# A shifted-window attention block with an MLP: turning the MLP's data in 32x32 blocks on VectorE, and other places for the norms in the steps

**Profile.** The page is one execution under the profiler, slowest core; times in us unless marked ns, Lnnn a source line. Parts: engine busy times, 40 slices in busy tenths (PEclk is TensorE's granted clock), DMA queues, the critical chain, the costliest instruction groups (busy, mean ns, idle before and its releaser), DMA issues.

```text
span 242.8 us, 8095 instructions
## 1 busy us (share of the span) xinstructions
PE 213.5 (88%) x3344; PEld 121.5 (50%) x3344; DVE 166.4 (69%) x268; ACT 148.4 (61%) x219; POOL 110.2 (45%) x77
## 2 busy tenths in 40 slices
PE   0176489899999999999999999999999999988983
PEld 0143233465565556655665665566556655533331
DVE  5856546575886879687868785777676666557553
ACT  8362235666774777576667766766545665597660
POOL 6636982164309841891388068520801430403500
PEclk9999657999999999999999999999999999999998
DMA  6828635545504632263264035304610000001222
GB/s 196 224 67 255 183 126 180 176 136 178 155 7 155 196 99 74 84 188 109 90 185 125 10 123 165 113 9 156 199 49 1 4 5 5 3 0 43 96 107 102
DMA packets 25495, 26.57 MB, mean 109 GB/s; under 512 B 3744, under 2 KB 22944, under 8 KB 25344
## 3 DMA queue, kind: packets, MB, share of 16 engines
q1 hardware_dynamic: 24356, 25.08, 32.9%
q10 hardware_dynamic: 1104, 0.99, 1.5%
HBM read 17.01 MB, written 8.78 MB: 106 GB/s over the span
## 4 chain that ended last, share of the span: by engine, by line
issue 35%; PE 34%; POOL 19%; DVE 4%; ACT 3%; DMA 2%; ACTq 1%; POOLq 0%; DVEq 0%
PE pav L856 5%; POOL rstd L341 5%; PE ps L823 5%; POOL parts L355 4%; POOL xc L333 4%; PE ps L836 3%; PE ps L791 3%; PE ps L873 2%; POOL yn L348 2%; PE pch L935 2%; POOL X L361 2%; PE pav L887 2%; PE pch L923 2%; ACT prob L653 2%; PE ps L809 2%
## 5 line engine op out<-in xcount | busy, mean ns | idle before, releaser
L454 DVE TENSOR_REDUCE negm<-ps 128x8 f32<-128x1024 f32 x64 | 78.0, 1221 | 29.2 <-PE ps L809 28.9
L653 ACT ACTIVATE prob<-ps 128x1024 f32<-128x1024 f32 x64 | 65.4, 1022 | 28.8 <-PE ps L836 28.8
L341 POOL TENSOR_TENSOR rstd<-var,neghalf 128x16 f32<-128x16 f32 x16 | 47.0, 2936 | 73.5 <-DVE var L425 73.4
L823 PE MATMUL ps<-rel_j,id_b 96*32 96x512 bf16 x512 | 40.1, 387 | 2.3 <-ACT prob L653 2.3
L856 PE MATMUL pav<-prob,va 128*32 128x128 f32 x1024 | 41.2, 279 | 0.0
L856 PEld LDWEIGHTS pav<-prob,va 128*32 128x32 f32 x1024 | 24.1, 109 | 13.1 <-issue 6.3
L809 PE MATMUL ps<-k_rows,q_rows 64*128 64x128 bf16 x512 | 25.9, 223 | 4.1 <-DMA k_rows<-slots 4.0
L791 PE MATMUL ps<-rel_i,ident_b 64*64 64x512 bf16 x256 | 27.2, 415 | 0.2 <-DVE negm L454 0.2
L836 PE MATMUL ps<-q_rows,k_rows 64*128 64x128 bf16 x512 | 25.6, 220 | 0.1
L355 POOL TENSOR_TENSOR parts<-rest,parts 128x512 bf16<-128x512 f32 x16 | 18.5, 1159 | 15.2 <-ACT parts L637 15.2
L648 ACT ACTIVATE m_hi<-pq 16x128 bf16<-16x128 f32 x32 | 8.4, 264 | 25.7 <-PE pq L779 25.7
(11 more groups left out here) (108 smaller groups left out, 308.3 us busy)
## 6 DMA issues: line engine op xcount, KB each, us to landing
slots<-parts SPq DMA_DIRECT2D x24, 256.0 KB, 2.5
q_rows<-slots SPq DMA_DIRECT2D x42, 128.0 KB
k_rows<-slots SPq DMA_DIRECT2D x42, 128.0 KB
X<-x_tok SPq DMA_DIRECT2D x8, 256.0 KB, 3.7
y_tok<-res SPq DMA_DIRECT2D x7, 256.0 KB, 2.0
q_rows<-slots SPq DMA_DIRECT2D x12, 64.0 KB, 2.4
k_rows<-slots ACTq DMA_DIRECT2D x12, 64.0 KB, 2.5
q_rows<-m_hi SPq DMA_DIRECT2D x32, 4.0 KB
```

Of the source, the lines that this page charges most:

```text
L341: pool.tensor_tensor(rstd[:, i, :], var[:, i, :], neghalf[:], ALU.pow).then_inc(rstd_done[i], 1)
L454: dve.tensor_reduce(dst, first_home(j)[:].rearrange("p (a u n) -> p a u n", u=2, n=TOK), AX.X, ALU.max, negate=True).then_inc(max_done, 1)
L653: act.activation(prob[:, j % NPROB, :], ps2[:], ACT.Exp).then_inc(exp_done, 1)
L823: pe.matmul(ps2[32 * c:32 * (c + 1), 512 * e:512 * (e + 1)], id3_b[0:96, :], rel_j[0:96, c, e].unsqueeze(2).to_broadcast([96, 2, 2, TOK]), ...
```

**Timings so far.**

- median of 3 runs (lowest to highest): 244.12 us (243.93 to 245.58)
- the profiled execution: time, span: 244.59 us, 242.8 us
- TensorE (PE) busy: 213.5 us, 88%
- VectorE (DVE) busy: 166.4 us, 69%
- ScalarE (ACT) busy: 148.4 us, 61%
- GpSimd (POOL) busy: 110.2 us, 45%

**Reference program.**

```python
y = _layernorm(x, g1, b1)
y = jnp.roll(y, (-2, -2), axis=(1, 2))            # then 128 windows of 128 tokens
qkv = xw @ qkv_w + qkv_b
attn = softmax(q * SCALE @ k.T + bias + mask)     # 4 heads, 128 x 128 for each window
o = (attn @ v) @ proj_w + proj_b
x = x + roll_back(o)
z = _layernorm(x, g2, b2)
z = gelu(z @ fc1_w + fc1_b) @ fc2_w + fc2_b       # 32 -> 128 -> 32 channels
return x + z
```

**Patch.** The transposes between tokens and channels on both sides of the MLP become block transposes of 32x32 on VectorE, one instruction for an image: since an image has 32 channels to a window, a 32x32 block holds all channels of 32 tokens of one window. `yT2` is written from `yn` directly (`channels_second`), and the output of fc2 goes from PSUM to the tile `m_tok` (`mlp_tokens`), which is added to `X`. The bias of fc2, now one value for each column, is added to `X` by GpSimd ahead of that (`add_mlp_bias`). The output of fc2 alternates between two PSUM tiles. In the steps, the parts of the two norms, the remainders and the middle parts stand at other steps or in another order, fc1 of image 0 stands behind the scores of its step instead of ahead of them, and the last products of the attention are reordered against fc1 and fc2.

```diff
         def mlp_home(m, lo):
-            return pav if m < B - 1 else (Q1 if lo else Q0)
-
-        def out_home(lo):
-            return pav if lo else pch
+            return (pav, pch)[m % 2] if m < B - 1 else (Q1 if lo else Q0)
+
...
-                after(pool, yTp_done[i], seq)
+                if i == 1 and seq:
+                    after(pool, yT2_done, seq - 1)
+                else:
+                    after(pool, yTp_done[i], seq)
...
+            def add_mlp_bias(m):
+                pool.wait_ge(xc_done[1], m + 2)
+                pool.tensor_tensor(per_window(img(m)), per_window(img(m)),
+                                   P("fc2b").unsqueeze(1).to_broadcast([128, WPI, C]), ALU.add).then_inc(xmb_done, 1)
 
...
                 if s == 0 and 0 <= b - 2 < B - 2:
                     scale(second_norm(b - 2))
-                if s == 2 and b < B:
-                    add_proj_bias(b)
-                if s == 2 and b + 3 < B:
+                if s == 1 and 0 <= b - 2 < B - 2:
+                    add_mlp_bias(b - 2)
+                if s == 1 and b + 3 < B:
                     center(first_norm(b + 3), b + 3)
                 if s == 2 and n < B:
                     low_part(n, 0)
-                if s == 4 and b + 3 < B:
+                if s == 2 and b < B:
+                    add_proj_bias(b)
+                if s == 4 and 0 <= b - 1 < B - 2:
+                    center(second_norm(b - 1), b - 1)
+                if s == 4 and n < B:
+                    low_part(n, 1)
+                if s == 5 and b + 3 < B:
                     power(first_norm(b + 3))
-                if s == 5 and n < B:
-                    low_part(n, 1)
-                if s == 5 and 0 <= b - 1 < B - 2:
-                    center(second_norm(b - 1), b - 1)
-                if s == 6 and b + 3 < B:
                     scale(first_norm(b + 3))
                 if s == 7 and 0 <= b - 1 < B:
                     power(second_norm(b - 1))
+                if p == PAIRS:
+                    add_mlp_bias(B - 2)
...
+            add_mlp_bias(B - 1)
...
-            def mlp_out(m, lo=0, hi=512):
+            def mlp_tokens(m, lo=0, hi=512):
                 dve.wait_ge(fc2_done, m + 1 + lo // 256)
-                after(dve, mlp_done, m)
-                dve.tensor_scalar(mT2[:, lo:hi], mlp_home(m, lo)[:, lo:hi], P("fc2b"), None, ALU.add).then_inc(mT2_done, 1)
+                after(dve, res_done, m)
+                dve.transpose(m_tok[:, lo:hi], mlp_home(m, lo)[:, lo:hi]).then_inc(mtok_done, 1)
 
             def add_residual(m, lo=0, hi=512):
-                dve.wait_ge(mlp_done, m + 1 + lo // 256)
+                dve.wait_ge(mtok_done, m + 1 + lo // 256)
+                dve.wait_ge(xmb_done, m + 1)
                 after(dve, d_out[m % 2], 16 * (m // 2))
-                dve.tensor_tensor(res[:, m % 2, lo:hi], out_home(lo)[:, lo:hi], img(m)[:, lo:hi], ALU.add).then_inc(res_done, 1)
-
-            def copy_yT2(m, src):
+                dve.tensor_tensor(res[:, m % 2, lo:hi], m_tok[:, lo:hi], img(m)[:, lo:hi], ALU.add).then_inc(res_done, 1)
+
+            def channels_second(m):
                 i, seq = second_norm(m)
-                dve.wait_ge(yTp_done[i], seq + 1)
-                dve.tensor_copy(yT2[:, m, :], src).then_inc(yT2_done, 1)
+                dve.wait_ge(yn_done[i], seq + 1)
+                dve.transpose(yT2[:, m, :], yn[:, i, :]).then_inc(yT2_done, 1)
...
-                if s == 1 and 3 <= b + 3 < B:
+                if s == 0 and 3 <= b + 3 < B:
                     dve.wait_ge(d_x[b + 3], 16)
                     means(first_norm(b + 3), b + 3)
                 if p % 4 == 2 and 0 <= (p - 6) // 4 < OCTETS:
                     normalize((p - 6) // 4)
-                if p >= 0 and n < B and s in (1, 4):
-                    remainder(n, s // 4, (Q1, Q0)[s // 4])
+                if p >= 0 and n < B and s in (1, 3):
+                    remainder(n, s // 2, (Q1, Q0)[s // 2])
+                if s == 6 and 0 <= b - 2 < B - 2:
+                    channels_second(b - 2)
...
-            copy_yT2(B - 2, ps2[:, 0:512])
+            channels_second(B - 2)
             copy_oT(OCTETS - 1)
             normalize(OCTETS - 1)
-            mlp_out(0)
             copy_onT(OCTETS - 1)
+            mlp_tokens(0)
             add_attention(OCTETS - 1)
             dve.wait_ge(x2_done, OCTETS)
             means(second_norm(B - 1), B - 1)
             center(second_norm(B - 1), B - 1)
-            mlp_out(1)
             add_residual(0)
+            mlp_tokens(1)
             variances(second_norm(B - 1))
             add_residual(1)
             for m in range(2, B - 1):
-                mlp_out(m)
+                mlp_tokens(m)
                 add_residual(m)
-                if m == B - 4:
-                    copy_yT2(B - 1, ps2[:, 0:512])
+                if m == B - 5:
+                    channels_second(B - 1)
             for half in range(2):
-                mlp_out(B - 1, 256 * half, 256 * (half + 1))
-            for half in range(2):
+                mlp_tokens(B - 1, 256 * half, 256 * (half + 1))
...
-                    if s in (1, 3):
-                        high_part(n, s // 2, (Q1, Q0)[s // 2])
-                    if s in (2, 4):
-                        middle_part(n, s // 2 - 1)
+                    if s == 1:
+                        high_part(n, 0, Q1)
+                    if s == 2:
+                        high_part(n, 1, Q0)
...
-                if s == 7 and 0 <= b - 2 < B - 3:
-                    copy_yT2(b - 2, Q0)
-                if p == PAIRS - 5:
-                    copy_yT2(B - 3, Q0)
...
+                if p >= 0 and n < B and s in (1, 3):
+                    middle_part(n, s // 2)
...
-                if s == 6 and 0 <= b - 1 < B - 2:
+                if s == 5 and 0 <= b - 1 < B - 2:
                     square(second_norm(b - 1))
...
-            def transpose_second(m, dst):
-                i, seq = second_norm(m)
                 pe.wait_ge(yn_done[i], seq + 1)
                 for g in range(NG):
                     mm = pe.transpose(dst[:, 128 * g:128 * (g + 1)], yn[:, i, 128 * g:128 * (g + 1)], P("ident"))
...
                     pe.wait_ge(mmid_done, GROUPS)
-                    pe.wait_ge(yT2_done, B - 2)
+                    pe.wait_ge(va_done, B)
                 else:
                     pe.wait_ge(gelu_done, 2 * m - 1)
                 if m == 1:
-                    pe.wait_ge(yT2_done, B - 1)
+                    pe.wait_ge(exp_done, PAIRS)
...
                     pe.wait_ge(oT_done, OCTETS)
+                elif m == 1:
+                    pe.wait_ge(x2_done, OCTETS)
                 elif m < B - 1:
-                    pe.wait_ge(mT2_done, m)
+                    pe.wait_ge(mtok_done, m - 1)
...
-            def transpose_out(m, first=0, last=NG):
-                pe.wait_ge(mT2_done, m + 1 + first // 2)
-                if m == 0:
-                    pe.wait_ge(x2_done, OCTETS)
-                after(pe, res_done, m)
-                for g in range(first, last):
-                    mm = pe.transpose(out_home(128 * first)[:, 128 * g:128 * (g + 1)], mT2[:, 128 * g:128 * (g + 1)], P("ident"))
-                mm.then_inc(mlp_done, 1)
...
-                if s == 7 and 0 <= b - 2 < B - 3:
-                    pe.wait_ge(va_done, min(b + 2, B))
-                    transpose_second(b - 2, Q0)
-                if p == PAIRS - 5:
-                    pe.wait_ge(yT2_done, B - 3)
-                    transpose_second(B - 3, Q0)
-                if p == PAIRS - 2:
-                    fc1(0)
...
+                if p == PAIRS - 2:
+                    fc1(0)
 
             project_out(OCTETS - 2)
             weighted_values(PAIRS - 2)
-            pe.wait_ge(exp_done, PAIRS)
-            transpose_second(B - 2, ps2)
             weighted_values(PAIRS - 1)
             tokens_first(OCTETS - 1)
             fc1(1)
+            channels_first(OCTETS - 1)
             fc2(0)
-            channels_first(OCTETS - 1)
+            project_out(OCTETS - 1)
             fc1(2)
-            project_out(OCTETS - 1)
             fc2(1)
-            transpose_out(0)
-            fc1(3)
-            transpose_out(1)
-            fc2(2)
-            fc1(4)
-            transpose_out(2)
-            fc2(3)
-            fc1(5)
-            transpose_out(3)
-            fc2(4)
-            fc1(6)
-            transpose_out(4)
-            pe.wait_ge(gelu_done, 2 * (B - 2))
-            transpose_second(B - 1, ps2)
-            fc2(5)
-            fc1(7)
-            transpose_out(5)
-            fc2(6)
-            fc2(7)
-            transpose_out(6)
-            for half in range(2):
-                transpose_out(B - 1, 2 * half, 2 * half + 2)
+            for m in range(3, B):
+                fc1(m)
+                fc2(m - 1)
+            fc2(B - 1)
```

(28 more changed lines are left out.)

**Outcome.** Run time went down by 3.7%.

The changed kernel takes 235.81 us (median; 235.23 to 236.59), beside 244.85 us (243.93 to 245.72) of the kernel before in the same rounds: a ratio of 0.9633, 95% interval 0.9579 to 0.9687, so 9.0 us less. The profiled execution took 236.02 us, with a span of 234.2 us against 242.8 us.

A forecast was written before the change was run, and what follows sets the result against it. TensorE was taken to bound the attention's steps, a loop through TensorE and ScalarE the MLP. Gains of 2 + 4.5 + 0.8 + 1.2 = 8.5 us gave 235.6 us, range 231.5 to 240.5.

The forecast's parts named there:

- the steps: Attention steps: transposes off TensorE and a shorter onT wait give about 3 us, less 1 us for VectorE: 2 us left.
- the end: Last GELU's end to last DMA, 3.8 us: one transposing stage less takes 1.2 us from them.
- the MLP: MLP at the end: without transposes ScalarE bounds an image at about 2.2 us instead of 2.65 us; 4.5 us gained.
- fc1 of image 0 behind the scores: Attention steps: fc1 placed behind the scores lets the exponential start about 0.8 us earlier.
- TensorE's transposes: Attention steps: an image's four transposes fill 0.60 us but overlap neighbours; a comparable step without them was about 0.3 us shorter.
- ScalarE's wait: Attention steps: the norm's new places and ScalarE's missing copy should remove most of the 0.29 us wait for onT.
- VectorE's new work: Step 6: a block transpose, priced at 0.68 us like a same-size copy, barely fits VectorE's idle time; 1 us taken back.
- The rival: Block transpose takes 1.4 to 2 us, delays row maximum, VectorE bounds MLP at 2.7 us or more; about 247 us; slower 0.05.

**Why the prediction was right.**

The forecast was 235.6 us in a range of 231.5 to 240.5; measured were 235.81 us, 9.0 us less than before. The sum held by luck, because its errors cancelled: the steps and the end gained 2.7 us more than forecast, the MLP and fc1 2.4 us less.

**The steps: 2 us forecast, 4.1 us measured.** This was the mis-sized term, and the largest part of the outcome. The forecast took 6 x 0.55 us for TensorE's transposes and ScalarE's wait together, and gave 1 us back for VectorE's new work. By the starts of the exponentials, the steps from the second image on gained 4.3 us, of which 0.2 us belong to the moved fc1 below. The main cause is the order of the norm's parts: before, GpSimd centred the second norm only after a 2.9 us power and a 1.2 us subtraction for other images, ScalarE's square waited 1.2 us for it, and behind the square stood the copy of the normalized attention output (onT), for which TensorE then waited 0.59 us in image 1 and 0.3 us in images 2 to 4, and the next exponential. With only the new places on the old kernel the steps gained 2.6 us and the kernel took 242.8 us beside 244.8 us; moving just that one centring call ahead of the power removed all four waits and gave 2.0 us of the 2.6 us. The changed kernel with the old places back kept only 0.6 us of the steps' gain and took 239.6 us.

Term by term: for the transposes the forecast had six times 0.3 us, 1.8 us, and once the order is changed that is what they gave, 0.30 us in each of images 2 to 7. For the wait it had six times 0.25 us, 1.5 us; the order gave 2.6 us. For VectorE's new work it took back 1 us; 0.3 us were lost. The size of the wait was read from a step in which the transposes hid half of it, and another 0.8 us came from a step the forecast did not name (between exponentials 1 and 2 of images 2 to 4).

**The two parts were added up as if independent; they are not.** Over the end of one image's steps the transposes off TensorE alone were worth 0.03 us, the order alone 0.39 us, both 0.68 us. While the late onT set the length, TensorE's transposes cost nothing: taken away, they only made TensorE's wait grow from 0.29 to 0.59 us. Once the wait was gone the four transposes of an image cost 0.3 us, as forecast.

**VectorE's block transposes: 1 us given back in the forecast, at most 0.3 us measured.** The forecast priced one by the copy of the same size at 0.68 us; it takes 0.70 us from SBUF and 0.72 us from PSUM for 128x512 fp32. The steps at which it runs are as long as with the order alone (2.70 us) or shorter. It filled the 0.39 us that VectorE had waited for scores there. One other step, in image 6, is 0.32 us longer in every kernel with these transposes (2.72 against 2.40 us), since VectorE starts a row maximum late; what held it up the traces don't show, and it stays open. The Trainium skill, page VectorE: DVE Perf Modes, section The three transpose paths, says that VectorE turns separate 32x32 blocks only, not a whole 128x128 tile. This kernel fits that, since a window has 32 channels, and the runs agree: one instruction of 0.70 us turned an image in such blocks, and the MLP reads it so. It replaces four TensorE transposes (0.60 us) and a copy out of PSUM (0.6 us).

**The MLP: 4.5 us forecast, 2.7 us measured.** The forecast called the old MLP a loop through TensorE and ScalarE, and the new one bound by ScalarE at 2.2 us an image. It is the other way round. Before, in the steady part, TensorE was the bound. Its timeline in the kernel before:

```profile
225.63 0.66 PE L897 MATMUL pch<-par,mT 128*128 128x128 f32 x4
226.22 1.07 PE L887 MATMUL pav<-k_rows,par 128*32 128x512 f32 x8
227.21 0.70 PE L873 MATMUL pq<-yT,w_s 32*128 32x512 f32 x2
...
228.28 0.66 PE L897 MATMUL pch<-par,mT 128*128 128x128 f32 x4
```

Transposes, fc2 and fc1 follow each other with no idle time between them, 2.65 us (225.63 to 228.28). After the change the interval is 2.42 us: fc1 of the next image waits for the first GELU of this one (a PSUM bank comes free), and that image's first GELU waits for all of fc1; 1.11 us of GELU, 1.14 us of fc1 and 0.17 us between them make the loop. Cutting the second GELU to half its columns left the interval at 2.42 us; cutting the first by the same amount brought it to 2.07 us, TensorE's own time. So a steady image gained 0.23 us where the forecast had 0.45 us. From the first GELU of image 0 to that of image 7 the MLP took 20.28 us before and 17.58 us after; the intervals after are 2.4 us but for one of 3.08 us, in which TensorE still does attention work.

**fc1 of image 0 behind the scores: 0.8 us forecast, 0.2 us measured.** Of the exponentials, numbered 0 to 63, 62 starts 2.07 us after the one before it instead of 2.99 us, a gain of 0.92 us; 63 then 2.78 us later instead of 2.06 us, a loss of 0.72 us. The 1.1 us of fc1 were moved by one step, not taken away.

**The end: 1.2 us forecast, 1.8 us measured.** From the end of the last GELU to the span's end it is 4.72 us instead of 6.53 us. One trip through TensorE is gone. By the old trace, VectorE was besides still adding image 6 until 238.70 us, 2.4 us after the last GELU, before it came to the last image; that this is the rest of the 1.8 us was not tried apart.

**The rival did not come in.** For the slower side the block transpose had to take 1.4 to 2 us; it takes 0.70 us.

**What to carry to other kernels.**

When an engine with an in-order list waits for a side task (here a norm's square), look at what else stands in that list: a 1.2 us wait cost 0.4 to 0.7 us per image because a copy that TensorE needed was queued behind it, and one call moved ahead of a long operation on a third engine removed most of it. Two removals that act on the same stretch are not to be added: the one that is off the current bound pays only after the other is made. When work is taken off the engine that bounds a loop, write down each cycle of waits that remains (here GELU, fc1, GELU through a reused PSUM bank) with its durations, and not only the busy time of the next engine.

**What the runs showed of the hardware.**

- A block transpose on VectorE (128x512 fp32, each 32x32 block by itself) takes 0.70 us from SBUF and 0.72 us from PSUM, 0.45 us for 256 columns; the plain copy of 128x512 out of PSUM takes 0.69 us. So a block transpose out of PSUM takes 0.03 us more than the copy.
- GpSimd held up VectorE where both had fp32 operands in SBUF: a two-input operation of 0.69 us on VectorE took 1.70 us when it started 0.14 us after one of 1.28 us on GpSimd, and 0.69 us when GpSimd's was moved away; the moved one then stretched another addition from 0.69 to 1.67 us. The Trainium skill, page SBUF — State Buffer, section SBUF: two separate sides, describes a pair of ports shared by the two and held for a whole instruction by the one that starts first; a VectorE operation with two SBUF inputs needs them against a GpSimd operation that reads SBUF. The trace agrees in the main: GpSimd's remaining 1.14 us and the operation's own 0.69 us make 1.83 us, 0.13 us more than measured. The stretched scaling cost no time: with it short, fc1 of image 1 started at 210.98 instead of 210.99 us.
- An output DMA of 256 KB mostly landed 2.0 us after its issue, but one or two in every trace took 2.7 to 4.3 us. In two of the traces VectorE then waited for the buffer, 1.03 and 1.47 us. The cause stays open.
- Four transposes of 128x128 fp32 show as 0.60 us busy on TensorE but lengthen a step by 0.30 us (2.70 against 2.40 us in images 5 and 6), since they overlap their neighbours.
